# Mixture stage: order of the first part's scatter, of the logits and of the shared expert's weight split, and the engine that evicts the down product

**Profiler page.** One profiled execution on the slowest core, in us unless ns is written; L12 is line 12 of the kernel. 1 busy time (PEld: TensorE's weight loads), 2 busy tenths in 40 slices (PEclk: granted clock), 3 DMA queues, 4 the chain that ended last, 5 costly groups with the idle time before them and its releaser, 6 DMA issues. The chain is left out here.

```text
span 1286.0 us, 23538 instructions
## 1 busy us (share of the span) xinstructions
PE 990.4 (77%) x6698; PEld 838.4 (65%) x6698; DVE 949.0 (74%) x2801; ACT 659.6 (51%) x1703; POOL 635.7 (49%) x596
## 2 busy tenths in 40 slices
PE   3489999999999947655878987883494587785895
PEld 2379999999999947544766776662383344443684
DVE  4789999999999957996766777774555367753465
ACT  5357776776777745552444444442430255545453
POOL 5567777777777735285887555564300001111022
PEclk9679999999999986676999998997596577866897
DMA  5096000000000035133666665554163232200101
GB/s 221 5 302 179 1 0 0 0 0 0 0 0 0 1 123 231 38 106 118 133 130 117 101 125 92 100 89 83 51 238 123 64 83 71 86 17 27 52 17 49
DMA packets 83368, 101.99 MB, mean 79 GB/s; under 512 B 9925, under 2 KB 73176, under 8 KB 82904
## 3 DMA queue, kind: packets, MB, share of 16 engines
q1 hardware_dynamic: 66680, 80.00, 19.9%
q0 software_dynamic: 16608, 21.01, 10.3%
HBM read 51.47 MB, written 49.22 MB: 78 GB/s over the span
## 5 line engine op out<-in xcount | busy, mean ns | idle before, releaser
L1119 POOL DMA_INDIRECT sums<-y,token_ids x94 | 146.5, 1559 | 83.4 <-DVE y L1376 61.8
L739 POOL TENSOR_TENSOR probs<-probs,inv 128x256 f32<-128x256 f32 (+1 forms) x128 | 125.9, 1002 | 101.0 <-DVE inv L767 101.0
L1418 PE MATMUL up_ps<-up_high_w,xt 128*128 (+1 forms) x440 | 143.2, 369 | 23.3 <-issue 19.6
L818 DVE TENSOR_TENSOR qpart<-qb,trig 64x512 f32<-64x512 f32 x128 | 135.1, 1055 | 7.7 <-ACT qb L685 4.9
L291 POOL TENSOR_TENSOR r_rstd<-r_ve,minus_half 128x2 f32<-128x2 f32 x24 | 16.7, 698 | 240.5 <-DVE r_ve L279 240.5
L1418 PEld LDWEIGHTS up_ps<-up_high_w,xt 128*128 128x128 f32 x440 | 86.9, 205 | 44.4 <-issue 40.6
L723 ACT ACTIVATE probs<-probs,neg 128x128 f32<-128x128 f32 (+1 forms) x256 | 113.9, 460 | 3.6 <-DVE neg L788 3.6
L1826 PE MATMUL ws_ps<-k_stack,q_stack 50*128 50x256 f32 x256 | 70.6, 401 | 57.5 <-DVE wtop L1918 24.9
L1489 PE MATMUL y_ps<-down_high_w,ht 128*128 (+1 forms) x220 | 71.6, 344 | 52.9 <-DVE y L1372 27.9
L1918 DVE TENSOR_REDUCE wtop<-ws_ps 128x2 f32<-128x512 f32 x128 | 83.2, 687 | 35.6 <-PE ws_ps L1826 35.0
L1899 ACT ACTIVATE wprobs<-wst_ps 128x1024 f32<-128x1024 f32 x64 | 65.4, 1024 | 73.7 <-PE wst_ps L1851 73.6
(11 more groups left out here) (246 smaller groups left out, 3569.3 us busy)
## 6 DMA issues: line engine op xcount, KB each, us to landing
sorted<-blank SPq DMA_DIRECT2D x2, 6227.5 KB, 25.7
shared_space<-sorted SPq DMA_DIRECT2D x94, 132.5 KB, 2.4
qk_scratch<-wqk SPq DMA_DIRECT2D x16, 512.0 KB, 3.3
q_stack<-qk_scratch SPq DMA_DIRECT2D x96, 64.0 KB
k_stack<-qk_scratch SPq DMA_DIRECT2D x96, 64.0 KB
up_raw<-in_up SPq DMA_DIRECT2D x8, 704.0 KB, 9.1
sums<-blank SPq DMA_DIRECT2D x2, 1152.0 KB, 26.6
codes<-in_codes SPq DMA_DIRECT2D x1, 2304.0 KB, 8.5
```

The lines of the kernel that those rows point to most:

```text
L739: ins = pool.tensor_tensor(probs[:, j % 4, :, cols], probs[:, j % 4, :, cols], inv[:, j % 4, t:4:2].rearrange("p (u o) -> p u o", o=1).to_ ...
L818: ins = dve.tensor_tensor(qpart[a:a + 64, :].rearrange("p (u t) -> p u t", u=2), qb[z:z + 64, r, :].rearrange("p (u t) -> p u t", u=2), w[ ...
L1119: pool.indirect_dma_start(m.io["sums"][q][j % 2], bass.IndirectOffsetOnAxis(ids[:, tile_number(i) % 8:tile_number(i) % 8 + 1], 0), y[:, i ...
L1418: mm = pe.matmul(out, xt[:, r, part, kt * P:(kt + 1) * P], weights(of, kt), start=kt == 0 and (part, of) == (0, 0), stop=last and kt == KT ...
```

**Starting point.**

| what | before |
|---|---|
| median of the runs | 1284.7 us |
| the profiled execution | 1287.34 us, span 1286.0 us |
| granted clock over the span | 0.866 |
| busy: PE, DVE, ACT, POOL | 990.4, 949.0, 659.6, 635.7 us |
| first shared job's cast of `xt` (ACT L1189) | starts at 488.76 us |
| scatter of both halves (POOL L1113), 64 DMAs | 539.8 to 689.5 us |
| loads of tiles (SyncE L1057), 94 | 591.8 to 863.6 us |
| eviction of a shared job's down product (DVE L1372) | 0.41 us each, 16 of them |
| eviction of a tile's down product (DVE L1376), 94 | 604.7 to 881.2 us, 478 ns median |
| PE waits for DVE's shared evictions (L1372), 455 to 605 us | 27.9 us in 12 waits, longest 12.0 |

**Task.**

```python
x = x + _layernorm(attention(_layernorm(x)))      # the stage before
x = x + _layernorm(_L0_ffn_ref(_layernorm(x)))    # this stage
...
T, D, H, NE = 256, 256, 176, 16
logits = jnp.einsum('ed,btd->bte', gate_w, x)
scores = jax.nn.sigmoid(logits) + gate_b
weights, indices = jax.lax.top_k(scores, 4)
weights = weights / weights.sum(-1, keepdims=True)
shared_out = jax.nn.silu(x @ w1_shared) * (x @ w3_shared) @ w2_shared
h3 = jax.nn.silu((x @ w1_routed[e]) * (x @ w3_routed[e]))
routed_out = sum over the token's four experts of weight * (h3 @ w2_routed[e])
return shared_out + routed_out
```

**Patch.**

- `LJOB` goes from 5 to 4: the list of positions begins one norm step earlier.
- The split of the shared expert's weights (`unit_high(0)`, `unit_low(0)`) stands after the first norm steps and not ahead of the third.
- TensorE does a shared job's logits ahead of its up product, and only the up product waits for the split weights.
- The first half's 32 scatters, which stood in one run at position 10, go in four groups of eight at positions 9, 11, 13 and 15, with the norm steps of positions 10, 12 and 14 between them.
- The second half's 32 scatters stood one to a position from 20 on. Now eight stand at position 19, the other 24 one to a position from 21 on. GpSimd's wait for the last shared stores goes from position 20 to 24.
- ScalarE evicts the down product, with the scale by the tile's weight, and not VectorE.

```diff
-    LSHIFT, LADD, LSTAT, LNORM, LJOB = 1, 2, 3, 4, 5
+    LSHIFT, LADD, LSTAT, LNORM, LJOB = 1, 2, 3, 4, 4
...
+        def scatters(pos):
+
+            turns = [p for p in range(routing_position(0) + 1, NT, 2)]
+            if pos in turns:
+                each = TOPK * 2 * (PARTS[0][1] - PARTS[0][0]) // len(turns)
+                k = turns.index(pos)
+                return [(0, n) for n in range(k * each, (k + 1) * each)]
+            every = TOPK * 2 * (PARTS[1][1] - PARTS[1][0])
+            early = every // 4
+            if pos == NT + LY - 1:
+                return [(1, n) for n in range(early)]
+            n = early + pos - first_tile[0] - 1
+            return [(1, n)] if early <= n < every else []
...
-                if pos == NT - 2 * LSTAT:
-                    for n in range(TOPK * 2 * rows_of(PARTS[0]) // T):
-                        scatter(0, n)
-                if pos == first_tile[0]:
+                for q, n in scatters(pos):
+                    scatter(q, n)
+                if pos == first_tile[0] + LY:
                     for i in range(NT - ADDS, NT):
                         row_out(pool, i)
-                for q in range(1, len(PARTS)):
-                    if 0 <= (n := pos - first_tile[q - 1]) < TOPK * 2 * rows_of(PARTS[q]) // T:
-                        scatter(q, n)
...
-                    unit_high(0)
                 norm_step(k)
+            unit_high(0)
...
+                if job := at(pos, LY):
+                    i, r = job[0], job[0] % ADDS
+                    act.wait_ge(down_done, i + 1)
+                    if i >= ADDS:
+                        row_out(act, i - ADDS)
+                    if job[1] == "shared":
+                        act.copy(y[:, r, :], y_ps[:, 0:D]).then_inc(y_out, 1)
+                    else:
+                        n = tile_number(i)
+                        act.wait_ge(weight_ready, n + 1)
+                        act.activation(y[:, r, :], y_ps[:, 0:D], ACT.Copy, scale=weight[:, n % 8:n % 8 + 1]).then_inc(y_out, 1)
...
-                    unit_low(0)
                 norm_step(k)
+            unit_low(0)
...
-                if job := at(pos, LY):
...
-                        dve.tensor_scalar(y[:, r, :], y_ps[:, 0:D], weight[:, n % 8:n % 8 + 1], None, ALU.mult).then_inc(y_out, 1)
...
-                    if i == 0:
-                        pe.wait_ge(w_low, 1)
                     if i == NT:
                         pe.wait_ge(w_low, UNITS)
                     if job[1] == "shared":
-                        split_rows(up_ps[r][:, 0:2 * HE], r, lambda of, kt: up[of][:, NE * UPW + kt * 2 * HE:NE * UPW + (kt + 1) * 2 * HE], True
-                                   ).then_inc(up_done, 1)
                         for q in range(1, len(PARTS)):
                             if i == 2 * PARTS[q][0]:
                                 pe.wait_ge(rank_read, q)
                         split_rows(log_ps[:, i, :], r, lambda of, kt: gate[:, of, kt * NE:(kt + 1) * NE], True).then_inc(log_done, 1)
+                        if i == 0:
+                            pe.wait_ge(w_low, 1)
+                        split_rows(up_ps[r][:, 0:2 * HE], r, lambda of, kt: up[of][:, NE * UPW + kt * 2 * HE:NE * UPW + (kt + 1) * 2 * HE], True
+                                   ).then_inc(up_done, 1)
```

**Effect.** Change in run time: -1.6%.

The kernel takes 1264.71 us after the change (median of 4 runs, 1263.3 to 1269.06), against 1284.97 us before (median of 4). The ratio is 0.9839, with a 95% interval of 0.9805 to 0.9873: 20.3 us faster. The profiled execution took 1264.4 us, with a span of 1263.1 us and a granted clock of 0.864 (before 0.866).

A forecast was written before the change was run, and what follows sets the result against it. It took two chains, GpSimd's scatters and VectorE's work, to bound the tiles' start, and busy TensorE to leave little gain in later tiles. 9 + 3 + 2 = 14 us off 1284.7; predicted 1270.5 us, between 1261 and 1278.

The forecast's parts named there:

- That relieving VectorE brings little among the tiles, 2 us: Later tiles: with TensorE busy 53.03 of 60 us, moving the eviction to ScalarE brings only 2 us, around the tail steps.
- That seven or eight scatters leave the first tiles, worth 3 us: First tiles, where GpSimd both scatters and adds: seven or eight scatters leave, at some 0.4 us a tile, 3 us.
- That the scatters end last in the kernel before, and with the change end 13 us sooner: Before the first tile: GpSimd's scatters end last; they could end 16 us sooner, less 3 us for norm steps between.
- That the chain through VectorE gains 11 to 13 us, of which a stall at job 14 takes 2 us back: VectorE, first route to second tile table: 6 to 8 us plus 5 us of evictions, 11 to 13; a stall may take 2.
- the 9 us forecast: Start of the tiles: first tile 11 us earlier, less 2 us for a possible stall, so 9 us.
- The stall at job 14: Position 14, before the tiles: normed rows wait behind 16 scatters, which may take 2 us of the earlier start.
- its strongest risk: Before the tiles: groups of eight scatters delay the last two sequences' factors, first tile starts later, 1291 us; slower: 0.04.

**Why the prediction was right about the time and wrong about the place.**

**The main cause.** The kernel became faster because the down product's eviction moved to ScalarE. That part alone took the kernel to 1263.8 us (ratio 0.9828, 0.9784 to 0.9871), as far as the whole change with 1264.7 us (0.9839, 0.9805 to 0.9873). Without that part the rest of the change made it 0.5% slower (1.0047, 1.002 to 1.0074).

**The mechanism.** One bank holds the down product, and TensorE can't begin a tile's down product before the tile ahead of it is evicted. VectorE came to the eviction only after the low part of a later tile's `xt`, the ids and the pick, and that low part itself waited for ScalarE's cast of transposes that TensorE issues behind the down product. This closed a loop of 2.77 us a tile: down product, transposes, cast, low part, eviction, next down product. The bank came free when TensorE was already there: the product started 0.25 us after the eviction's end, and the gap ahead of it came 28 times in 30 tiles (7 times after the change). With VectorE still evicting, but ahead of the low part, at the start of its position, the same 30 plain tiles took 76.3 us, against 82.6 us before and 77.5 us with ScalarE alone, while VectorE's busy time stayed at 59 us. So what was bought there is an earlier free bank and not a lighter VectorE. The whole kernel with that edit took 1268.6 us (0.9846). What then held evictions up in these tiles was GpSimd's adds, which free the buffers of `y`: 9.9 us in 12 waits with VectorE evicting first, 6.0 us in 7 waits of ScalarE after the change.

**That relieving VectorE brings little among the tiles, 2 us.** This step failed. It was read from TensorE's 53.03 busy us of 60: 88% busy looked like a bound. But the period was set by the loop above, and TensorE's slack in it shows as gaps that the profile called "issue", 11.3 us ahead of the down product and 13.0 us ahead of the up product in 30 tiles (5.5 and 7.4 us after the change). With the change the same 30 tiles took 6.4 us less, and the 39 behind them 15.1 us less. The prediction asked how busy VectorE and ScalarE were, and should have asked what the eviction stood behind in VectorE's order.

**That seven or eight scatters leave the first tiles, worth 3 us.** This held. The first 24 adds took 72.6 us instead of 75.9 us with the change, and 75.9 us still where only the eviction was moved.

**That the scatters end last in the kernel before, and with the change end 13 us sooner.** The direction held: they started 12.1 us and ended 9.3 us sooner. But they had not held the first tile before either, though its load at 591.8 us was put down to them. It stood right behind SyncE's store at 591.4 us of the last shared result, which VectorE evicted at 590.92 us, while the last scatter was issued at 586.99 us. By the scatters alone the load could have started some 2.3 us sooner (an estimate: 586.99 us and the 2.5 us from issue to load that were measured where the load did wait for them). So ending them 9.3 us sooner brought nothing by itself. With the eviction alone moved, the chain through VectorE ended first, and the first tile was loaded 3.0 us sooner, held by the scatters.

**That the chain through VectorE gains 11 to 13 us, of which a stall at job 14 takes 2 us back.** This step failed, and most of it by one line of the diff. The route of the first half was to come 6 to 8 us sooner, and came 2.8 us sooner (526.70 against 529.54 us); the first tile was loaded 0.6 us later than before. The shorter lead (`LJOB` 4 for 5) was taken as a gain, as one norm step less stands ahead of the first job. In fact the normed rows of each pair of jobs were then written just before TensorE wanted them (17.1 us in 7 waits of TensorE for ScalarE's rows, besides the one ahead of the first job, where the kernel before had no such wait), and the last pair's factors waited behind 16 scatters instead of eight. With the old lead put back and all else kept, the kernel took 1254.0 us (0.9731, 0.968 to 0.9782), and the first add came 10.6 us sooner. With it the start is 8.9 us shorter than before (130.1 against 139.0 us from the attention's last write to the first add). That is the size of the 9 us forecast, but by another route: the forecast had counted the shorter lead among its sources, and it was the lead that spent them. The granted clock over jobs 9 to 15 was 0.66 with the shorter lead and 0.79 with the old; what share of the loss is the clock was not isolated. The stall at job 14 was foreseen at 2 us; against the kernel with the old lead the lag grew from 3.7 us at job 13 to 10.2 us at job 15. The outcome that the forecast had named as its strongest risk, late factors that hold back the last jobs and the second route, is what happened at the start: the second tile table came 2.8 us and the first add 1.2 us later than before. Only the gain among the tiles hid it.

**The sum.** The terms 9, 3 and 2 us taken from 1284.7 us give 1270.7 us; the forecast said 1270.5 us. It lies 5.8 us above the measured time because two misses partly cancel, which is luck: 11 us too much at the start (9 sooner forecast, 2 later measured), 20 us too little among the tiles (5 forecast, 24.7 measured; the two profiled executions differ by 22.9 us, the medians by 20.3 us). The direction and the range held; the account behind them did not.

Whether the logits ahead of the up product, the later split of the shared weights or the scatters in groups cost or gain anything by themselves at the start was not isolated. The two kernels that differ in the eviction differ in the start by 2.2 us without the rest of the change and by 8.8 us with it. So the parts are not additive there.

**What to carry to other kernels.**

When several engines hand one single buffer around, look at where its release stands in the releasing engine's order before you look at that engine's load; here moving one instruction to the front of the position gave 16.5 us, and moving it to another engine 21.3 us. Follow the loop round: if what stands ahead of the release waits, by way of other engines, for the engine that wants the buffer, the loop's time is the period, however idle each engine looks. A gap booked as "issue" that recurs in every period on the busiest engine is worth treating as a wait: compare its end with the end of whatever frees the buffer. Where two chains end close together, read which of them the next step really follows before a gain on either is counted. Starting a pipeline one step sooner can take away the slack of every later step, as it did here for 10.7 us: check the producer of each stage's input against the work newly placed ahead of it.

**What the runs showed of the hardware that was not expected.**

GpSimd's scatters take 0.97 us each in the median of 64, but seven before the change took 1.65 to 2.34 us, and seven after it 1.54 to 2.49 us. All of these lie over VectorE's weight splits. The kernel before, timelines of VectorE and GpSimd:

```profile
545.20 1.62 DVE L1236 TENSOR_TENSOR up_low_w<-up_raw,up_high_w 128x1408 fp32r<-128x1408 f32 x1
545.78 1.88 POOL L1113 DMA_INDIRECT sorted<-rows,scatter_rows  x1 [0.30 <-issue]
546.74 0.68 DVE L1238 TENSOR_TENSOR down_low_w<-down_raw,down_high_w 128x512 fp32r<-128x512 f32 x1
547.44 0.69 DVE L1241 TENSOR_TENSOR rest_low_w<-rest_raw,rest_rounded 64x512 fp32r<-64x512 f32 x1
```

This one takes 0.9 us more than the median, and it ends at 547.66 us, 0.2 us after the second of the three. The overlap is seen, its cause was not isolated. The Trainium skill's page "SBUF — State Buffer", section "SBUF: two separate sides", describes a port pair that VectorE and GpSimd share under an exclusive lock, and a DMA issued by GpSimd whose descriptors wait while VectorE runs an operation in a 2-port mode. The same page of the Trainium skill, section "Who interferes with whom", says that a `tensor_tensor` has no such mode and did not stall a DMA in its probe, but that with both inputs in SBUF it contends with GpSimd's reads. In this case only `tensor_tensor` operations with both inputs in SBUF lie over the long scatter of 1.88 us, so the measurement differs from what the probe saw. It would agree with the rule on reads if the scatter, which takes its row numbers from SBUF, counts as such a read; no run here shows whether it does.
